# Unread bf16 matmuls on TensorE while VectorE computes the drop box

**Trace summary.** How to read it: one execution, slowest core, us unless ns; L and a number is a source line. 1 busy time by engine, 2 the same in 40 slices (tenths; PEclk the granted TensorE clock), 3 DMA queues, 4 the chain that set the end, 5 groups by cost and what they waited for, 6 DMA issues and landing times.

```text
span 9470.4 us, 272894 instructions
## 1 busy us (share of the span) xinstructions
PE 8157.2 (86%) x109194; PEld 4140.2 (44%) x109194; DVE 5923.9 (63%) x10471; ACT 4797.0 (51%) x6549; POOL 3947.8 (42%) x2198
## 2 busy tenths in 40 slices
PE   5888988889888898888979889798897988979889
PEld 3344444434444354443444434444344453444434
DVE  3756747567475674756747567475665756657466
ACT  4454554545545455454554545545455454554545
POOL 1452534525345253442524425244362543525435
PEclk9998999989999899998999999899998998999989
DMA  0000000000000000000000000000000000000000
GB/s 12 9 9 8 2 14 3 9 8 2 16 2 9 8 2 15 2 9 8 2 15 2 9 8 2 15 2 9 8 2 15 2 9 8 3 14 2 9 1 9
DMA packets 14857, 71.04 MB, mean 8 GB/s; under 512 B 8672, under 2 KB 9408, under 8 KB 9408
## 3 DMA queue, kind: packets, MB, share of 16 engines
q1 hardware_dynamic: 13504, 52.37, 1.5%
HBM read 26.67 MB, written 25.69 MB: 6 GB/s over the span
## 4 chain that ended last, share of the span: by engine, by line
PE 62%; DVE 15%; issue 13%; ACT 7%; POOL 3%; DVEq 0%; ACTq 0%; POOLq 0%
PE ps L800 20%; PE ps L770 13%; PE ps L789 9%; DVE nm L1113 5%; PE ps L811 5%; PE ps L704 2%; PE ps L698 2%; DVE ex L943 2%; DVE nmax L934 2%; ACT k L420 2%; PE ps L736 1%; POOL za L342 1%; PE ps L633 1%; PE ps L606 1%; PE ps L611 1%
## 5 line engine op out<-in xcount | busy, mean ns | idle before, releaser
L1113 DVE TENSOR_REDUCE nm<-ps 112x1 f32<-112x448 f32 x6272 | 3705.0, 622 | 1154.8 <-PE ps L770 1139.0
L362 POOL TENSOR_TENSOR psum<-p 128x896 f32<-128x896 f32 x1344 | 2841.0, 2114 | 2524.9 <-ACT p L545 2512.3
L545 ACT ACTIVATE p<-ps 128x896 f32<-128x896 f32 (+1 forms) x2800 | 2566.8, 917 | 2470.9 <-PE ps L789 2374.8
L770 PE MATMUL ps<-kst,qst 96*32 96x448 bf16 (+1 forms) x25088 | 2477.1, 365 | 278.1 <-DVE nm L1113 238.8
L800 PE MATMUL ps<-p,vt 128*32 128x448 f32 x22400 | 2708.3, 543 | 9.2 <-ACT acc L552 8.9
L789 PE MATMUL ps<-qst,kst 99*32 99x448 bf16 x21952 | 1670.7, 355 | 10.9 <-ACT qst L535 10.9
L770 PEld LDWEIGHTS ps<-kst,qst 96*32 96x32 bf16 (+1 forms) x25088 | 728.2, 93 | 1691.8 <-DVE nm L1113 1329.1
L789 PEld LDWEIGHTS ps<-qst,kst 99*32 99x32 bf16 x21952 | 717.1, 98 | 571.0 <-issue 306.9
L800 PEld LDWEIGHTS ps<-p,vt 128*32 128x32 f32 x22400 | 733.6, 110 | 304.4 <-ACT p L545 102.0
L325 POOL TENSOR_TENSOR ex<-ex,rden 128x784 f32<-128x784 f32 x256 | 414.4, 1641 | 1023.0 <-DVE rden L956 1023.0
L811 PE MATMUL ps<-psum,ones 128*32 128x224 f32 x10752 | 790.8, 352 | 36.9 <-POOL psum L367 36.9
(11 more groups left out here) (186 smaller groups left out, 8276.8 us busy)
## 6 DMA issues: line engine op xcount, KB each, us to landing
x<-in_x SPq DMA_DIRECT2D x16, 1568.0 KB, 6.4
out<-y SPq DMA_DIRECT2D x16, 1568.0 KB, 7.0
vec<-in_qkv_b SPq DMA_DIRECT2D x24, 0.1 KB, 1.5
sel<-in_sel SPq DMA_DIRECT2D x1, 144.0 KB, 2.3
spread<-in_spread SPq DMA_DIRECT2D x1, 128.0 KB, 2.3
wproj<-in_proj_w SPq DMA_DIRECT2D x8, 4.0 KB, 1.7
wfc<-in_fc_w SPq DMA_DIRECT2D x3, 32.0 KB, 2.1
wqk<-in_WqT SPq DMA_DIRECT2D x6, 2.0 KB, 1.9
```

The source lines that it names most:

```text
L362: nc.gpsimd.tensor_tensor(psum2[:, kk % RS, :, :], p[:, 2 * kk % RING, :, :], p[:, (2 * kk + 1) % RING, :, :], ALU.add).then_inc(s_p2s, 1)
L545: nc.scalar.activation(p[0:m, t % RING, :, :], ps[0:m, bank(b, t):bank(b, t) + 2, 0:BQ], ACT.Exp).then_inc(s_p, 1)
L770: last = mm(ps[r:r + w, 6 + n % 2, 0:EC], qst[0:KP, i, at + r:at + r + w], kst[0:KP, i, e * EC:e * EC + EC], start=True, stop=True)
L1113: v.tensor_reduce(nm2[:, i * QT + j, e:e + 1], ps[0:NT, 6 + n % 2, 0:EC], X_AXIS, ALU.max).then_inc(s_m, 1)
```

**Old kernel.**

| what | value |
|---|---|
| median of 3 runs | 9506.87 us (9461.83 to 9511.85) |
| the profiled execution's own time | 9472.2 us |
| its span | 9470.4 us |
| granted TensorE clock, mean | 0.935 |
| PE busy | 8157.2 us, 86% |
| DVE busy | 5923.9 us, 63% |
| ACT busy | 4797.0 us, 51% |
| POOL busy | 3947.8 us, 42% |
| chain that ended last, by engine | PE 62%, DVE 15%, issue 13%, ACT 7%, POOL 3% |

**Task.**

```python
x = L0(x)   # layer norm, attention in 7 x 7 windows, layer norm, MLP
x = L1(x)   # low and high frequencies, 1 x 1 convolutions, PReLU
# L2: gate and drop box
pooled = x.mean(axis=(2, 3))
hidden = relu(pooled @ w1.T)
M = sigmoid(hidden @ w2.T)
topk_idx = top_k(M, 38)                 # T is 1 for these channels
max_idx = argmax(x.reshape(B * C, H * W), axis=1)
S = 1 - (5 x 5 box around max_idx, clipped to the image)
x = where(T > 0, x * S * (H * W / S.sum()), x)
# L3: full attention over the 3136 positions
q, k, v = Wq x, Wk x, Wv x              # 8, 8 and 64 channels
x = softmax(q.T k) applied to v, + x
```

**Modification.** A helper issues matmuls of 384 columns with a 96 x 96 part of `sel` as weights, into bank 7 of PSUM. Fourteen are issued behind the last convolution matmul of L1, and 64 behind the gate's matmuls, in each of the 16 rounds. Nothing waits for them or reads what they write.

```diff
+                def keep_busy(count):
+
+                    for _ in range(count):
+                        mm(ps[0:KP, 7, 0:4 * KP], sel[:, 0, 0, :], sel[:, :, :, :].rearrange("p i a c -> p (i a c)"), start=True, stop=True)
+
+                keep_busy(14)
                 pe.wait_ge(s_pool, pr + 1)
                 mm(ps[0:64, 0, 0:1], w1[:, :], st[:, 0:1], start=True, stop=True).then_inc(s_hid, 1)
                 pe.wait_ge(s_hida, pr + 1)
                 for i in range(2):
                     r = slice(32 * i, 32 * i + 32)
                     mm(ps[C * i:C * i + C, 1, 0:C], hidden[r, 0:1].broadcast_to([32, C]), w2[r, :], start=True, stop=True).then_inc(s_zr, 1)
+                keep_busy(64)
```

**Effect.** Slower: a run takes 1.2% more time than it did.

The changed kernel is slower. Its median is 9602.63 us (9600.63 to 9608.84, 4 runs); the kernel before has 9495.41 us (9461.83 to 9511.85, 4 runs). The ratio is 1.0119, 95% interval 1.0088 to 1.0149.

A forecast was written before the change was run, and what follows sets the result against it. Where the change acts, the chain through VectorE was taken to set the pace, not TensorE. Savings of 0.8, 0.8 and 0.9 make 2.5 us an image pair, 40 us in 16: from 9507 to 9467 us, range 9410 to 9560.

The forecast's parts named there:

- the clock would hold through the gap: Between the last L1 convolution matmul and the first query-key matmul: unread matmuls fill idle TensorE, clock still full at 857.
- the 64 would take 11 us and end before the pair: Behind the gate's matmuls: 64 unread matmuls run from 845.3 to 856.2, just short of the first query-key matmul at 857.06.
- The way to the slower side that was named: In the gap: clock falls anyway, 64 matmuls take 22 us, first query-key matmul some 10 us late; about 9640 us; slower 0.16.
- the preparation's first matmuls, at full clock, would make a round 2.5 us shorter: Attention's preparation: first and second query-key pairs save 0.8 us each, values and third pair 0.9; 40 us in 16.
- later falls of the clock would move "at no net that I can name": Later in the same stage: the clock's falls may shift, with no net time named for it.
- VectorE's maxima pace the stage behind: Behind the first preparation matmuls: VectorE's row maxima set the pace, moving the gain forward without adding to it.

**Why the prediction was wrong.**

The forecast was 0.4% less, 9467 us; the kernel became 1.2% slower, 9602.63 us. The main cause: in 14 of the 16 rounds, instead of 2, TensorE's clock falls to half in the middle of the attention's preparation and stays there to its end, and each such round, called long here, takes 11 us more (67.6 instead of 56.6 us). Twelve more such rounds are some 130 us; less what the full clock at the start gives back, the preparations took 100 us more in all, of the 132 us between the two traces. With part of the score matmuls of this stage issued twice, no round is long and the changed kernel takes 9467.89 us.

- **That the clock would hold through the gap.** Half right. The 14 matmuls, put ahead of the gate, took 2.44 us as forecast and did not keep the clock: the grant still fell as the gate's matmuls began (0.59 in 855 to 859 of the trace). The 64 behind the gate brought it back by 863, and the first query-key pair ran at the upper level, 0.92 instead of 1.81 us. The Trainium skill, "TensorE: Matmul & The Clock Gate", Part 1, has the clock gate set by how busy TensorE has lately been; this case's gap agrees, with 0.50 while TensorE was idle in the kernel before and 1.00 in 863 to 867 of the kernel after.
- **That the 64 would take 11 us and end before the pair.** Missed. Begun at half clock, they took 13.45 us, and the first query-key pair came 1.4 us late in 15 rounds, 20 us in all. The way to the slower side that was named was this mechanism at full size, 22 us for the 64 and 9640 us in all (its own terms, 10 us late less 2.5 in 16 pairs, give about 9630). The time came near it, but by another cause, and that nearness is luck: with 50 matmuls the overrun is gone and the kernel takes 9620.22 us.
- **That the preparation's first matmuls, at full clock, would make a round 2.5 us shorter.** Right mechanism, oversized. Between two kernels without long rounds it is 1.8 us a round, 28.7 in all; less the overrun, about 8 us are left, and the medians show nothing of them (with part of the score matmuls issued twice in both, 9460.18 without the unread matmuls and 9467.89 with them).
- **That later falls of the clock would move "at no net that I can name".** This is the step that failed: the term was put at nothing, and it measured some 130 us. The rows were there: the trace before already had two rounds at 0.50 over 54 us, with preparations of 70.6 us instead of 58.7. The same code, begun 0.1 to 0.5 us later against the clock's fall than in 13 of the 14 short rounds, took 12 us more. With two of 16 rounds on the wrong side, a change that shifts this stage by 1 to 2 us stakes up to 14 times 12 us against a gain of 16 times 2.5. The sum held the gain and left the stake out.
- **That VectorE's maxima pace the stage behind.** True only at full clock. At half, the work on one chunk of 448 keys takes 10.26 us against 6.55 us, and TensorE, busy for 9.4 of 10 us, becomes the pace.

What the runs show of the cause: the kernel before, with its preparation only delayed by 2.46 us and TensorE idle meanwhile, has 11 rounds at half clock to the end of the preparation and takes 9617.12 us. So neither the added matmuls nor the full clock at the start is needed. The changed kernel, delayed by 0.5 us more, has 7 short rounds in its trace, three of them with the clock at 1.00 from the batch of 64 to the score chunks, so the full clock does not force a long one either. Load is not what throttles: more score matmuls remove every long round, in both kernels. What stays open is which position is good, and why the clock, once down, stays down in one round and comes back within 4 us in another. Moving the changed kernel's preparation 0.5 and 1.1 us later, which I expected to help, gave 9649.06 and 9679.02 us. How the new share of long rounds divides between the delay of 1.4 us and the early part's gain of 2 us was not taken further; with the gain alone (50 matmuls) all 16 rounds are long.

**What to carry to other kernels.**

Where a trace shows a stage at two durations in different rounds of one loop, look for the granted clock of that stage round by round before any change that shifts it: the share of slow rounds is part of the sum. Ask also where the clock costs most before placing unread matmuls: here the gap cost under 2 us a round, and the score stage behind it 11 in every round that went long. An unread batch sized for full speed has to be sized by the clock at which it will start, since it blocks the queue behind it.

**What the runs showed of the hardware that was not expected.**

- A fall of the clock can last with TensorE hardly ever idle: 9.43 and 9.44 us busy of 10, at 0.50, from 900 to 920 us. The Trainium skill, "TensorE: Matmul & The Clock Gate", "HAM oscillation", puts the danger in idle gaps; here the waits inside that stretch were at most 0.36 us, and the clock stayed down, so for this stage the measurement decides. Doubling part of the narrow score matmuls (32 columns of weights, four of them 0.37 us at full clock) lifted the stretch to 0.94, in all 16 rounds.
- The same loop body, in one execution, took 583.6 to 597.1 us a round in the kernel before, by the starts of the index search. The Trainium skill, "TensorE: Matmul & The Clock Gate", Part 1, has the clock gate watch a free-running window; rounds of the same code with two durations agree with that. Executions of one kernel can differ as well: 9586.34 to 9678.95 us for the changed kernel moved by 0.5 us, of which only the shortest was profiled.
- Four VectorE operations of 784 float32 columns beside GpSimd's box products took 4.22 us, against 0.63 us for one operation of this size with GpSimd idle (in L1, a minimum with zero and a product). Why was not tried.
